# Four layers on eight cores: weight transfers eight chunks ahead from the first attention on, and one wait for gamma alone

## The chip, the cores and the metric

The kernel runs on the 8 cores of one Trainium2 chip. The batch of 16 is split in eight, so each core computes 2 sequences of 128 tokens with a width of 256, with all weights, and no core talks to another. The time is that of the slowest core, in microseconds (us) on the device.

## What is computed

Four blocks, each added to x:

```python
x = x + _L0_xattn_ref(_layernorm(x), ctx, ctx, gamma)        # attention over channels, 8 heads, no weights
x = x + _L0_ffn_ref(_layernorm(x), ...)                      # mixture: 16 experts, top 4, clipped swiglu
x = x + _L1_xattn_ref(_layernorm(x), ctx, ...)               # self and cross attention, fp8-rounded inputs
x = x + _L1_ffn_ref(_layernorm(x), ...)                      # causal attention (16 heads), then 8 experts, top 2
```

In a mixture, each expert's result is `(silu(x @ w1[e]) * (x @ w3[e])) @ w2[e]` (in the first one with clipped gate and up parts), weighted by the router and summed. All weights are float32 in memory.

## The kernel before

The program is a row of stages, each a function that appends instructions to five engine queues: a (`layer0_attention`), b (`moe`, clipped), x (`ContextHeads`, keys and values of ctx, beside and behind b), c (`attention`, cross form), d (`attention`, causal form) and e (`moe` again). Engines run their queues in order and meet through semaphores. `double_norm` is the normalisation ahead of c and d.

**Order of work.** Inside a stage `ticks(steps, stages)` writes the order of one engine: in tick t it calls each function f of the list (lag, f) with t − lag. So what stands earlier in the list, or in an earlier tick, stands ahead in that engine's queue, and whatever it waits for holds up all behind it. Stage a has 16 steps (2 sequences, 8 heads), b has 16 (experts), c 16 (8 groups of heads, 2 sequences), d 8, e 16 (8 experts in halves).

**Weights.** A matrix multiplication with float32 weights is made of bf16 products: a weight is its upper part (rounded to bf16) plus a lower one (what is left). `Weights` keeps 60 chunks in 16 slots of 128 x 1536 for each part. Chunks 0 to 15 are b's, 16 to 19 x's, 20 to 35 c's, 36 to 43 d's, 44 to 59 e's. For a chunk n there are three actions, in this order:

- `load` (L176): POOL issues a transfer that casts the float32 chunk to bf16 in `parts[0]`. It waits until the slot is free (`used`) and until chunk n − 4 is negated.
- `negate` (L184): an ACT instruction writes minus the upper part to `parts[1]`, once the transfer has landed.
- `lower` (L195): POOL issues a transfer that adds the float32 chunk to `parts[1]`, which leaves the lower part. It waits until chunk n is negated and until the lower transfer of chunk n − 4 has landed.

`fetch(n)` is `lower(n)` and then `load(n + LEAD)`, LEAD being 4. PE waits for the lower transfer of the chunk that it needs (`Weights.wait`). In every stage a fetch stands in each tick of POOL's queue, for the chunk that is AHEAD = 4 steps in front of the stage, and ACT's negate in the same tick is for AHEAD + 1. In stage a they begin with its last steps: POOL's `fetch(u)` covers chunk u − 12, ACT's `negate(u)` chunk u − 11, and chunks outside the list are skipped.

**Order around them.** In a, POOL runs in a tick: value copy, square root for a norm, the scaling of the probabilities (L271, two steps back), fetch (four steps back). In b POOL runs fetch(u), then `second_part(u − 1)` (L498, the low part of the hidden values, for which PE's down projection waits). In e it runs fetch(u), then `second_part(u)`; ACT runs `gates(u)` (L535), `first_part(u)` (L543), `negate(u)`; PE runs `project(u)` (L580), `down(u − 1)` (L617). In d POOL runs fetch(u), then `rotate(u)` twice (L1185), which PE's `turn_qk(u)` (L1256) needs; ACT runs concat, value, evacuation of q and k, evacuation of the probabilities, `negate(u)`, exps. Behind b, ACT alternates five evacuations (L808) with four negations and then makes the scaled norms of c (L995).

**Small inputs.** SP issues x, head_mask, ctx, x, ctx, ctxT and then all small tensors, gamma the first of them. DVE's first `update` (u = 3, L323) waits for all small tensors.

## Time and profile before

| | us |
|---|---|
| median of 3 runs | 419.62 (418.57 to 425.46) |
| the profiled execution | 421.47 |
| its span on the slowest core (core 7) | 419.7 |
| spans of the other cores | 415.1 to 419.1 |

| engine | busy us | share of the span |
|---|---|---|
| PE | 356.9 | 85% |
| DVE | 262.9 | 63% |
| ACT | 261.3 | 62% |
| POOL | 206.9 | 49% |

The software queue, which carries the weights, takes 74.5% of the 16 DMA engines' time for 43.0 MB. The granted clock is 0.97 to 0.98 on all cores. A share is a mean over stages with different limits, so each stage has to be read by itself: a is 0 to 51 us, b to about 140, c from there to 273, d to 340, e to the end. PE's busy time includes matmuls on zeros (L102) whose only use is to keep PE active.

### The profile page before, as it was taken

To read this page: it belongs to the slowest core of one execution; us is meant where nothing else is said; L and a number is where in the kernel's file an instruction comes from. 1 tells how busy PE (TensorE), PEld (TensorE's weight loads), DVE (VectorE), ACT (ScalarE), POOL (GpSimd) and SP (SyncE) were. 2 spreads that over 40 slices of the span, in tenths; PEclk is the share of its full clock that TensorE was granted. 3 is DMA by queue.
4 is the path that set the end of the run, shared out by engine and by line. 5 is a ranking of instruction groups with operands and counts; after the bars stand their busy time and mean duration, and the time that the engine had idled before them with its cause. 6 is when DMAs were issued, how large, how long until landed. Compare 5 with 4: busy or idle time off the path is not lost.

```text
span 419.7 us, 7931 instructions; the slowest of 8 cores (415.1 to 419.7 us)
## 1 busy us (share of the span) xinstructions
PE 356.9 (85%) x2720; PEld 276.1 (66%) x2720; DVE 262.9 (63%) x822; ACT 261.3 (62%) x594; POOL 206.9 (49%) x264
## 2 busy tenths in 40 slices
PE   7899788877899815888999997688999979999795
PEld 4566366766686403677888886536776647888684
DVE  4565188778877247779999999865556452223222
ACT  3656675444455475799999997126777626665421
POOL 3747736544556422476657663146454023675422
PEclk9999999999999968899999999989999998999999
DMA  5006999999999995969888985039989224999950
GB/s 86 13 3 91 143 145 151 154 154 153 156 152 159 153 159 78 123 77 121 122 108 104 121 110 64 2 37 130 133 130 114 39 18 63 147 155 157 148 70 25
DMA packets 20951, 44.81 MB, mean 107 GB/s; under 512 B 4384, under 2 KB 5424, under 8 KB 20912
## 3 DMA queue, kind: packets, MB, share of 16 engines
q0 software_dynamic: 17280, 43.00, 74.5%
q1 hardware_dynamic: 3632, 1.31, 1.8%
q8 instruction: 22, 0.36, 0.4%
q14 instruction: 17, 0.14, 0.1%
HBM read 87.03 MB, written 0.26 MB: 208 GB/s over the span
## 4 chain that ended last, share of the span: by engine, by line
PE 28%; issue 19%; DVE 16%; DMA 16%; POOL 14%; ACT 5%; SPq 0%; POOLq 0%; DVEq 0%; ACTq 0%
DMA w_upper<-in_b_w 11%; PE ps L580 6%; POOL ca_rstd L1177 5%; POOL w_lower L195 4%; DVE ca_nq L1434 4%; DMA w_lower<-in_e_w 4%; DVE ca_stats L1408 3%; PE ps L1243 3%; PE ps L617 3%; PE ps L1264 3%; PE ps L370 3%; PE ps L392 2%; PE ps L1301 2%; POOL m_hT L498 2%; DVE ca_y L1473 2%
## 5 line engine op out<-in xcount | busy, mean ns | idle before, releaser
L184 ACT ACTIVATE w_lower<-w_upper 128x1536 bf16<-128x1536 bf16 (+2 forms) x60 | 82.4, 1374 | 47.4 <-DMA w_upper<-in_b_w 28.3
L580 PE MATMUL ps<-m_XT,w_upper 128*128 128x256 bf16 x512 | 87.2, 276 | 14.5 <-DMA w_lower<-in_b_w 11.4
L580 PE MATMUL ps<-m_XT,w_lower 128*128 128x256 bf16 x256 | 70.5, 275 | 0.0
L580 PEld LDWEIGHTS ps<-m_XT,w_upper 128*128 128x128 bf16 x512 | 49.1, 99 | 25.6 <-DMA w_lower<-in_b_w 14.9
L498 POOL TENSOR_TENSOR m_hT<-m_hid,m_hT 128x512 bf16<-128x512 f32 x32 | 41.7, 1302 | 30.3 <-ACT m_hT L543 30.3
L617 PE MATMUL ps<-w_upper,m_hT 128*128 128x256 bf16 x256 | 43.7, 273 | 2.8 <-POOL m_hT L498 2.8
L740 DVE TENSOR_TENSOR m_hid<-ps,m_sig 128x512 f32<-128x512 f32 x16 | 11.1, 692 | 49.2 <-ACT m_sig L535 49.2
L1243 PE MATMUL ps<-w_upper,ct_xs 128*128 128x256 bf16 (+1 forms) x256 | 35.4, 253 | 2.6 <-DVE ct_xs L1022 2.6
L617 PE MATMUL ps<-w_lower,m_hT 128*128 128x256 bf16 x128 | 34.9, 273 | 0.0
L1157 POOL TENSOR_TENSOR ca_prob<-ca_prob,ca_rsum 128x512 f32<-128x512 f32 x16 | 16.8, 1049 | 32.9 <-DVE ca_rsum L1466 32.9
L1177 POOL TENSOR_TENSOR ca_rstd<-ca_var,half 128x6 f32<-128x6 f32 x16 | 22.1, 1379 | 20.7 <-DVE ca_var L1426 20.7
L195 POOL DMA_DIRECT2D w_lower<-in_b_w x16 | 14.4, 902 | 32.4 <-ACT w_lower L184 32.4
L1365 ACT ACTIVATE ca_qk<-ps,cs_hw 128x256 f32<-128x256 f32 (+1 forms) x64 | 27.9, 544 | 2.9 <-PE ps L1256 2.9
L617 PEld LDWEIGHTS ps<-w_upper,m_hT 128*128 128x128 bf16 x256 | 24.8, 98 | 6.9 <-POOL m_hT L498 3.8
L1243 PE MATMUL ps<-w_lower,ct_xs 128*128 128x256 bf16 (+1 forms) x128 | 29.1, 253 | 0.0
L543 ACT ACTIVATE m_hT<-m_hid 128x512 bf16<-128x512 f32 x32 | 20.0, 624 | 12.5 <-DVE m_hid L740 12.2
L1243 PEld LDWEIGHTS ps<-w_upper,ct_xs 128*128 128x128 bf16 x256 | 23.4, 100 | 6.3 <-DVE ct_xs L1022 2.1
L580 PEld LDWEIGHTS ps<-m_XT,w_lower 128*128 128x128 bf16 x256 | 25.3, 99 | 3.2
L1354 ACT ACTIVATE ca_prob<-ps,ca_nmax 128x128 f32<-128x128 f32 x64 | 22.9, 383 | 5.6 <-DVE ca_nmax L1459 5.1
L1185 POOL TENSOR_TENSOR da_nq<-da_ra,da_rb 128x512 f32<-128x512 f32 (+1 forms) x16 | 14.0, 894 | 21.8 <-DVE da_rb L1450 21.8
L732 DVE SCALAR_TENSOR_TENSOR m_hid<-m_hid,m_sig 128x512 f32<-128x512 f32 x16 | 23.3, 1458 | 0.1
L713 DVE TENSOR_SCALAR m_gate<-ps,s_b_bias 128x256 f32<-128x256 f32 x32 | 14.0, 479 | 14.8 <-PE ps L580 14.8
(233 smaller groups left out, 937.0 us busy)
## 6 DMA issues: line engine op xcount, KB each, us to landing
w_upper<-in_b_w POOLq DMA_DIRECT2D x16, 384.0 KB, 17.6
w_lower<-in_b_w POOLq DMA_DIRECT2D x16, 384.0 KB, 16.8
w_upper<-in_e_w POOLq DMA_DIRECT2D x16, 384.0 KB, 8.7
w_lower<-in_e_w POOLq DMA_DIRECT2D x16, 384.0 KB, 10.1
w_upper<-in_c_w POOLq DMA_DIRECT2D x16, 320.0 KB, 12.1
w_lower<-in_c_w POOLq DMA_DIRECT2D x16, 320.0 KB, 6.1
w_upper<-in_d_w POOLq DMA_DIRECT2D x4, 384.0 KB, 7.4
w_lower<-in_d_w POOLq DMA_DIRECT2D x4, 384.0 KB, 6.3
```

Source lines behind the costliest of these rows:

```text
L184: act.activation(self.parts[1][:, s, cols], self.parts[0][:, s, cols], ACT.Copy, scale=-1.0).then_inc(self.negated, 1)
L195: pool.dma_start(self.parts[1][:, s, cols], self.chunks[n], accum_op=ALU.add).then_inc(self.lower_in[r], 16)
L498: pool.tensor_tensor(hT[:, s, 1].rearrange("p f t -> p (f t)"), hid[:, s, :], hT[:, s, 0].rearrange("p f t -> p (f t)"), ALU.subtract).the ...
L543: act.activation(hT[:, s, 0].rearrange("p f t -> p (f t)"), hid[:, s, :], ACT.Copy).then_inc(h_hi, 1)
L580: mm = pe.matmul(GU[:, 2 * (u % 2) + half, blocks(f)], w.part(a, FIRST + u, at, at + P), XT[:, b, ch, :], start=(ch == 0 and (a, b) == PRO ...
L617: mm = pe.matmul(OUT[:, e % 2 * B + t, 0:D], hT[:, u % 2, b, f, t * P:(t + 1) * P], w.part(a, FIRST + u, at, at + D), start=(part == 0 and ...
L732: dve.scalar_tensor_tensor(out=hid[:, s, :], in0=hid[:, s, :], scalar=1.0 - LIMIT, in1=sig[:, s, :], op0=ALU.max, op1=ALU.mult).then_inc(h ...
L1157: eng.tensor_tensor(prob[:, p], prob[:, p], rsum[:, p, :, None].to_broadcast([P, 4, P]), ALU.mult).then_inc(p_ok, 1)
L1177: pool.tensor_tensor(rstd[:, p, :], var[:, p, :], k.half[:, 0:NH], ALU.pow).then_inc(rstd_ok, 1)
L1243: mm = pe.matmul(QKV[:, bank, lo * P:hi * P], tokens(which, xpart, ch, b), weights, start=(ch == 0 and (wpart, xpart) == PRODUCTS[0]), sto ...
L1354: ins = act.activation(prob[:, p, h, :], S[:, h * P:(h + 1) * P], ACT.Exp, bias=nmax[:, p, h:h + 1], scale=-1.0, accum_out=sums[:, p, h:h ...
L1365: ins = act.activation(qk[:, p, a:b, :].rearrange("p h d -> p (h d)"), TQ[:, a // 4, a % 4 * P:(a % 4 + b - a) * P], ACT.Identity, bias=hw ...
```

## The change

The transfers begin at the start of stage a. POOL waits until x and ctx have landed, issues `load(0)`, then loads 1 to 3 in ticks 1 to 3, and `fetch` of chunks 0 to 7 in every second tick of stage a. DVE, no longer ACT, negates chunks 0 to 7 in every second tick of a, three ticks behind, and chunk 8 at the end of stage a; ACT goes on from chunk 9. In b and x the distance is 8 chunks (`BEFORE`) instead of 4. In c, d and e three tables (`LOADS`, `LOWERS`, `NEGATES`) say which chunks each tick loads, lowers and negates; −1 is the time of the stage's norm. `double_norm` gets `w` and issues the entry −1 ahead of its root on POOL. gamma is sent right behind head_mask, and head_mask's semaphore counts both; the wait for all small tensors in `update` goes away.

```diff
-    AHEAD = 4
     LEAD = 4
+    BEFORE = 8
+
+    LOADS = {
+        "c": {**{u: [32 + u] for u in range(4)}, **{u: [27 + u] for u in range(9, 16)}},
+        "d": {-1: [43, 44], 0: [45, 46], 1: [47], 2: [48, 49], 3: [50], 4: [51], 5: [52], 6: [53], 7: [54]},
+        "e": {-1: [55, 56], 0: [57], 1: [58], 2: [59]},
+    }
+    LOWERS = {
+        "c": {**{u: [28 + u] for u in range(8)}, 13: [36], 14: [37], 15: [38]},
+        "d": {-1: [39, 40], 0: [41, 42], 1: [43], 2: [44, 45], 3: [46], 4: [47], 5: [48], 6: [49], 7: [50]},
+        "e": {-1: [51, 52], **{u: [53 + u] for u in range(7)}},
+    }
+    NEGATES = {
+        "c": {**{u: [29 + u] for u in range(7)}, 11: [36], 12: [37], 13: [38], 14: [39], 15: [40]},
+        "d": {0: [41, 42], 1: [43, 44], 2: [45], 3: [46, 47], 4: [48], 5: [49], 6: [50], 7: [51]},
+        "e": {-1: [52], **{u: [53 + u] for u in range(7)}},
+    }
...
+    def negate_on_vector(self, dve, n):
+        s, cols = self.cols(n)
+        dve.wait_ge(self.upper_in[n % self.RING], 16 * (n // self.RING + 1))
+        dve.tensor_scalar(self.parts[1][:, s, cols], self.parts[0][:, s, cols], -1.0, None,
+                          ALU.mult).then_inc(self.negated, 1)
...
+    def planned(self, pool, tag, u):
+
+        for n in self.LOWERS[tag].get(u, ()):
+            self.lower(pool, n)
+        for n in self.LOADS[tag].get(u, ()):
+            self.load(pool, n)
+
+    def negate_planned(self, act, tag, u):
+        for n in self.NEGATES[tag].get(u, ()):
+            self.negate(act, n)
...
+        for b in range(B):
+            pool.wait_ge(x_in[b], 16)
+            pool.wait_ge(ctx_in[b], 16)
+        w.load(pool, 0)
...
         def fetch(u):
-            w.fetch(pool, u - (STEPS - w.AHEAD))
+            if u % 2 == 0:
+                w.fetch(pool, u // 2)
+
+        def load(u):
+            if 1 <= u < w.LEAD:
+                w.load(pool, u)
         later = lambda u: root(u) if u else None
-        ticks(STEPS, [(0, value), (0, later), (2, scale), (4, fetch)])
+        ticks(STEPS, [(0, value), (0, later), (2, scale), (0, load), (4, fetch)])
...
-            if u == 3:
-                dve.wait_ge(k.small_in, k.SMALL)
...
-        ticks(STEPS, [(-1, measure), (-1, query), (0, minimum), (1, reciprocal), (1, cross_scales), (5, update)])
+
+        def negate(u):
+            if u % 2 == 0:
+                w.negate_on_vector(dve, u // 2)
+        ticks(STEPS, [(-1, measure), (-1, query), (0, minimum), (1, reciprocal), (1, cross_scales), (3, negate),
+                      (5, update)])
+        w.negate_on_vector(dve, w.BEFORE)
...
-        ticks(STEPS, [(1, exps), (3, evacuate), (3, negate)])
+        ticks(STEPS, [(1, exps), (3, evacuate)])
...
         def fetch(u):
-            w.fetch(pool, FIRST + u + w.AHEAD)
+            if m.clipped:
+                w.fetch(pool, w.BEFORE + u)
+            else:
+                w.planned(pool, tag, u)
...
         def negate(u):
-            w.negate(act, FIRST + u + w.AHEAD + 1)
+            if m.clipped:
+                w.negate(act, w.BEFORE + u + 1)
+            else:
+                w.negate_planned(act, tag, u)
...
     def fetch(self, pool, i):
-        self.w.fetch(pool, self.FIRST + i + self.w.AHEAD)
+        self.w.fetch(pool, self.FIRST + i + self.w.BEFORE)
```

## Rows read from the trace of the kernel before

**Rows 1.** The page: GB/s of the queue in 40 slices, and the chain by line.
```profile
GB/s 86 13 3 91 143 145 151 154 154 153 156 152 159 153 159 78 123 77 121 122 108 104 121 110 64 2 37 130 133 130 114 39 18 63 147 155 157 148 70 25
...
DMA w_upper<-in_b_w 11%; PE ps L580 6%; POOL ca_rstd L1177 5%; POOL w_lower L195 4%; DVE ca_nq L1434 4%; DMA w_lower<-in_e_w 4%; DVE ca_stats L1408 3%; PE ps L1243 3%; PE ps L617 3%; PE ps L1264 3%; PE ps L370 3%; PE ps L392 2%; PE ps L1301 2%; POOL m_hT L498 2%; DVE ca_y L1473 2%
```

**Rows 2.** Table by stretch: length, busy PE, PEld, DVE, ACT, POOL, clock, DMA share, GB/s.
```profile
11.00:33.00 22.00, 20.92 (x104) 13.04 (x103) 13.49 (x38) 14.19 (x48) 13.65 (x22) 1.00 0.04 5
43.00:48.00 5.00, 4.11 (x22) 1.91 (x20) 0.54 (x2) 4.36 (x9) 4.68 (x8) 1.00 0.99 132
78.00:98.00 20.00, 16.41 (x144) 13.76 (x144) 15.96 (x28) 9.81 (x12) 9.73 (x12) 1.00 1.05 155
345.00:349.00 4.00, 3.83 (x21) 2.75 (x21) 2.75 (x16) 1.70 (x3) 0.00 (x0) 0.57 1.02 154
```

**Rows 3.** Timeline of ACT (start, us, line, operation, idle before and releaser), stages b, c.
```profile
60.47 0.63 ACT L533 ACTIVATE m_sig<-m_gate 128x512 f32<-128x512 f32 x1 [0.26 <-DVE m_gate L713]
...
69.99 1.48 ACT L184 ACTIVATE w_lower<-w_upper 128x1536 bf16<-128x1536 bf16 x1 [2.57 <-DMA w_upper<-in_b_w]
...
131.45 0.63 ACT L533 ACTIVATE m_sig<-m_gate 128x512 f32<-128x512 f32 x1 [0.97 <-DVE m_gate L713]
...
149.22 1.27 ACT L184 ACTIVATE w_lower<-w_upper 128x1280 bf16<-128x1280 bf16 x1 [2.74 <-DMA w_upper<-in_c_w]
...
150.87 1.47 ACT L995 ACTIVATE m_gate<-ps,cs_norm 128x256 bf16<-128x256 f32 x3
```

**Rows 4.** Timelines of POOL and of PE in the first attention.
```profile
8.71 1.25 POOL L259 TENSOR_TENSOR ctx<-ctxT,ctx 128x512 bf16<-128x512 f32 x1 [4.15 <-ACT ctx L334]
...
11.29 1.04 POOL L271 TENSOR_TENSOR a_prob<-a_prob,a_rsum 128x512 f32<-128x512 f32 x1
...
33.21 0.81 POOL L176 DMA_DIRECT2D w_upper<-in_b_w  x1
...
43.32 0.90 POOL L195 DMA_DIRECT2D w_lower<-in_b_w  x1
43.94 0.85 POOL L176 DMA_DIRECT2D w_upper<-in_b_w  x1
...
49.88 1.05 PE L392 MATMUL ps<-a_probT,a_vT 128*32 128x256 f32 x4 [1.56 <-ACT a_probT L350]
```

**Rows 5.** Timeline of DVE: scalings beside POOL's product and alone, and one of bf16.
```profile
19.83 1.10 DVE L300 TENSOR_SCALAR a_qm<-x,a_mv,a_rmask 128x256 f32<-128x256 f32 x1
...
22.06 0.39 DVE L300 TENSOR_SCALAR a_qm<-x,a_mv,a_rmask 128x256 f32<-128x256 f32 x1
...
152.83 0.43 DVE L924 TENSOR_SCALAR m_gate<-m_gate 128x1024 bf16<-128x1024 bf16 x1 [10.56 <-ACT m_gate L995]
```

**Rows 6.** Timelines of ACT, POOL and PE at the head of the causal attention (d).
```profile
282.24 1.05 ACT L184 ACTIVATE w_lower<-w_upper 128x1024 bf16<-128x1024 bf16 x1
...
286.26 1.49 ACT L184 ACTIVATE w_lower<-w_upper 128x1536 bf16<-128x1536 bf16 x1
...
282.86 1.68 POOL L1185 TENSOR_TENSOR da_nq<-da_ra,da_rb 128x512 f32<-128x512 f32 x2 [3.15 <-DVE da_rb L1450]
...
284.87 0.71 PE L1256 MATMUL ps<-ident,da_nq 128*128 128x128 f32 x5
```

**Rows 7.** Timelines of PE, POOL and ACT in the last mixture (e).
```profile
353.00 0.39 PE L617 MATMUL ps<-w_upper,m_hT 128*128 128x256 bf16 x2 [0.76 <-POOL m_hT L498]
...
376.59 0.38 PE L617 MATMUL ps<-w_upper,m_hT 128*128 128x256 bf16 x2
...
378.86 1.15 POOL L498 TENSOR_TENSOR m_hT<-m_hid,m_hT 128x512 bf16<-128x512 f32 x1 [0.89 <-ACT m_hT L543]
...
378.68 1.47 ACT L184 ACTIVATE w_lower<-w_upper 128x1536 bf16<-128x1536 bf16 x1
380.72 0.60 ACT L535 ACTIVATE m_sig<-ps 128x512 f32<-128x512 f32 x1 [0.57 <-PE ps L580]
...
399.94 0.60 ACT L535 ACTIVATE m_sig<-ps 128x512 f32<-128x512 f32 x1 [2.79 <-PE ps L580]
```

More of the change, by code:

```diff
@@ L71, in load_small @@
         self.small_in, self.db_zeroed = self.sem("small_in"), self.sem("db_zeroed")
-        self.first_in, self.SMALL = self.sem("first_in"), 16 * (len(names) - 1)
-        assert names[0] == "head_mask"
+        self.first_in, self.FIRST, self.SMALL = self.sem("first_in"), 16 * 2, 16 * (len(names) - 2)
+        assert names[:2] == ["head_mask", "gamma"]
         self.ctxn = self.sb(self.ctx, "ctxn", [P, B, D])
@@ L82, in _ @@
                 if b == 0:
-                    sp.dma_start(self.small["head_mask"][:], io["head_mask"]).then_inc(self.first_in, 16)
+                    for n in names[:2]:
+                        sp.dma_start(self.small[n][:], io[n]).then_inc(self.first_in, 16)
                 sp.dma_start(self.ctxn[:, b, :], io["ctx"][:, b, :]).then_inc(self.ctx_in[b], 16)
             sp.dma_start(self.ctxT[:], io["ctxT"]).then_inc(self.ctxT_in, 16)
-            for n in names[1:]:
+            for n in names[2:]:
                 if n == "b_db":
@@ L167, in load @@
     def load(self, pool, n):
-        if not 0 <= n < len(self.chunks):
-            return
         r, (s, cols) = n % self.RING, self.cols(n)
@@ L176, in load @@
         pool.dma_start(self.parts[0][:, s, cols], self.chunks[n]).then_inc(self.upper_in[r], 16)
+    def negate_on_vector(self, dve, n):
[3 more added lines that the diff above has]
+                          ALU.mult).then_inc(self.negated, 1)
     def negate(self, act, n):
-        if not 0 <= n < len(self.chunks):
-            return
         s, cols = self.cols(n)
+        if n == self.BEFORE + 1:
+            act.wait_ge(self.negated, n)
         act.wait_ge(self.upper_in[n % self.RING], 16 * (n // self.RING + 1))
@@ L187, in lower @@
     def lower(self, pool, n):
-        if not 0 <= n < len(self.chunks):
-            return
         r, (s, cols) = n % self.RING, self.cols(n)
@@ L294, in query @@
                 dve.wait_ge(rstd_ok, b + 1)
-                dve.wait_ge(k.first_in, 16)
+                dve.wait_ge(k.first_in, k.FIRST)
                 dve.tensor_scalar(rmask[:, :, b], hmask[:], rstd[:, b:b + 1], None, ALU.mult).then_inc(rmask_ok, 1)
@@ L351, in evacuate @@
                            ACT.Copy).then_inc(evac_ok, 1)
-        def negate(u):
-            w.negate(act, u - (STEPS - w.AHEAD - 1))
-        ticks(STEPS, [(1, exps), (3, evacuate), (3, negate)])
+        ticks(STEPS, [(1, exps), (3, evacuate)])
     @block.tensor
@@ L486, in _ @@
             pool.memset(mv[:], 0.0).then_inc(consts, 1)
+            w.planned(pool, tag, -1)
         for g in range(B):
@@ L507, in _ @@
         act.wait_ge(k.small_in, k.SMALL)
+        if rms:
+            w.negate_planned(act, tag, -1)
         act.wait_ge(turned, 1)
@@ L828, in _ @@
                 if f < self.CHUNKS:
-                    w.negate(act, FIRST + f + w.AHEAD + 1)
+                    w.negate(act, FIRST + f + w.BEFORE + 1)
     def after_norm(self):
@@ L838, in fetch, with double_norm @@
     def fetch(self, pool, i):
-        self.w.fetch(pool, self.FIRST + i + self.w.AHEAD)
-def double_norm(k: Kernel, tag, first, second, scope, src_ok, heads=None):
+        self.w.fetch(pool, self.FIRST + i + self.w.BEFORE)
+def double_norm(k: Kernel, w: Weights, tag, first, second, scope, src_ok, heads=None):
     x, ident, ps, block = k.x, k.ident, k.ps, k.block
@@ L867, in _ @@
             heads.fetch(pool, 0)
+        else:
+            w.planned(pool, tag, -1)
         for j in range(1 if first is None else 2):
@@ L984, in __init__ @@
         heads.after_moe()
-        TP, turned, _ = double_norm(k, "c", None, buf.norm, scope, src_ok, heads)
+        TP, turned, _ = double_norm(k, w, "c", None, buf.norm, scope, src_ok, heads)
         heads.after_norm()
@@ L1044, in __init__ @@
         fin_ok, hi_ok, self.lo_ok = k.sems("dt", "fin_ok hi_ok lo_ok")
-        TP, turned, first_norm = double_norm(k, "d", *norms, scope, src_ok)
+        TP, turned, first_norm = double_norm(k, w, "d", *norms, scope, src_ok)
         cols = lambda g: slice(g * P, (g + 1) * P)
@@ L1188, in fetch @@
         def fetch(u):
-            w.fetch(pool, FIRST + u + w.AHEAD)
+            w.planned(pool, tag, u)
         if cross:
@@ L1380, in negate @@
         def negate(u):
-            w.negate(act, FIRST + u + w.AHEAD + 1)
+            w.negate_planned(act, tag, u)
         def concat(u):
```

## The prediction

> **What bounds the kernel now.** I read the page first, then a table by stretch, then the timelines of the engines at each change of stage. The page's chain of waits [rows 1] names no single owner: the transfers of the first mixture's weights (stage b) hold the largest line, and PE, DVE and POOL share the rest. The GB/s line beside it shows where the queue is busy: almost nothing from 10 to 31 us (a slice is 10.5 us), then some 150 in nearly every slice to 157 us, again at about 357 to 399 us, with holes between. The stretches [rows 2] say the same: 5 GB/s in 11 to 33 us, 132 in 43 to 48, 155 in 78 to 98. So stage b is set by the queue. The other stages are not: the cross attention's steady part is DVE's, the causal attention (d) and most of the last mixture (e) are PE's, and in e only four steps wait for weights.
>
> I count the queue's work in units of one 384 KB transfer. A chunk needs an upper and a lower one: 2 units in b, 1.33 in x (256 KB), 1.67 in c (320 KB). The order in the queue is u0 to u3, then l0, u4, l1, u5 and so on, before and after the change, since LEAD stays 4. Up to and with u7 that is 12 units, up to u24 42.3. ACT negates chunk 7 at 69.99 and chunk 24 at 149.22, each as its upper lands [rows 3]: 79.2 us for 30.3 units, 2.61 us each. The first load is issued at 33.21 [rows 4]; I let 1.5 us pass until it flows, an estimate that nearly cancels since it stands on both sides. The first 12 units then take 35.3 us, 2.94 each, because the first four are issued singly and the queue is shallow. At 149.22 ACT is held by the upper of c's chunk, and its next job but one, the scaled norms at 150.87 [rows 3], opens the cross attention.
>
> **The change, first part: the head start.** POOL's first load comes when the low half of ctx is done: 8.71 + 1.25 [rows 4], plus 0.47 for gamma's descriptor put ahead of ctx and ctxT on SP (one more of SP's issues, bounded by 0 and 1 us): 10.4 instead of 33.21, 22.8 us earlier. But ACT's negations also run four chunks further ahead: what it must see landed before the scaled norms is now u28, 49.0 units instead of 42.3. That is 6.7 units or 17.4 us more. 5.4 us remain. The shallow start cost 35.3 − 12 × 2.61 = 4.0 us. Now four loads are issued within some 5 us, so the queue gets deep at once, but it runs beside the first attention, where 43 to 48 us show 132 GB/s against 155 [rows 2]. I take 2.75 us for each of the first 20 units, between 2.61 and 2.94: 2.8 us over the good rate. Gain: 5.4 + 4.0 − 2.8 = **6.5 us**; bounds 9.4 (all at 2.61) and 2.8 (20 at 2.94). u28 lands at about 142.7. The queue never runs dry: when an upper lands, three pairs stand behind it, as before.
>
> Attention itself: two loads (0.6 to 0.8 us each) come ahead of POOL's first product, at 11.29 now [rows 4]; with gamma's 0.5 the first turn is 1.7 to 2.0 us late, after which PE sets the pace again: in 11 to 33 us PE is busy 20.9 of 22 us and POOL 13.7 [rows 2], in which it must now also issue seven loads and four lowers, at 0.6 us from one to the next (43.32 to 43.94 [rows 4]), 6.6 us. It fits, narrowly. ACT loses its negations in the last ticks, where PE waits for it three times, 2.4 us in all (the longest wait 1.56 in [rows 4]). These two cancel. DVE takes nine negations. 1024 columns of bf16 take it 0.43 us [rows 5], so 1536 about 0.6, and no more than ACT's 1.48 for the same chunk [rows 3]; DVE has 8.5 of the 22 us free [rows 2]. The last one, of chunk 8, stands ahead of stage b's moments, and its upper is the 14th unit, due at 50.5 to 53: 0.6 to 3 us. I charge 0 for it: the queue, not the engines, still times b (u24 at about 125.3, where 15 steps at 3.93 us from 60.5 would end at 119.4), so up to 5 us of late start are covered; without that cover they cost themselves. The update's dropped wait frees nothing: the small tensors have landed long before it runs.
>
> In [rows 5] a DVE scaling takes 1.10 us where POOL's product runs beside it and 0.39 where it does not. The Trainium skill, SBUF — State Buffer, Who interferes with whom, says that a VectorE copy or scaling in a two-port mode and a GpSimd instruction exclude each other for their whole length, and that descriptors written by GpSimd wait too; by this rule, which the two durations agree with, the negations moved from ACT to DVE speak against the change; it is what the fourth rival builds on.
>
> **Second part: the order within a tick.** Before, ACT negates a chunk one tick ahead of POOL's lower for it. The new tables give both the same tick in d's ticks 0 to 3 (41 and 42; 43; 45; 46) and in e's ticks 0 to 6 (53 + u). POOL waits in `lower` for that negation, and behind POOL's fetch stands the product that PE needs. This is a new wait.
>
> *Stage d.* Now ACT negates at 282.24, POOL rotates at 282.86, PE turns at 284.87 [rows 6]. After: ACT negates 41 (1.05) and 42 (1.49) to 284.7, 0.3 to wake POOL, lower 42 and loads 45 and 46 (0.6 each) to 286.75, the rotation of 1.68 to 288.4: the turn is 3.6 us late. Tick 1: evacuation to 290.0, ACT negates 43 to 290.95, lower 43 and load 47, rotation 292.4 to 294.1: 4.4 late instead of 289.76. Tick 2: negation of 45 ends at 297.6, one lower, two loads, rotation to 301.3, against 295.87: 5.4 late. Tick 3: rotation done at 307.85, PE there at 308.05 against 302.5: 5.5 late, and PE-bound. From tick 4 the negation is a tick ahead again. **+5.5 us**; bounds 3.6 (only the first shows) and 7.5 (with slow matmuls after the gap).
>
> *Stage e.* A projection ends at 376.59, ACT's negation, right behind its first part, runs at 378.68 for 1.47, POOL's product 378.86 + 1.15, and PE's down projection would be ready 3.4 us after the projection's end; with a step of 3.93 us (2.62 + 1.31) it is not waited for [rows 7]. After: negation ends at 3.56, wake 0.31, lower 0.60, product 1.15: ready after 5.67 us, and 0.56 more where a load follows (ticks 0 to 2). Two steps are in flight, so down(u) is at least down(u−2) + 3.93 + 5.67. Down(0), at 353.00, moves to 355.75. Then 359.7, 365.9, 369.8, 375.5, 379.4, 385.1, and down(7) at 389.0; in the kernel before it is at 380.5. Loss 8.5 us. Gain: the four steps that wait for weights, gates from 380.72 to 399.94, 19.2 against 4 × 3.93 [rows 7], 3.5 us; weights now run nine ahead. From these rounded terms I take 9.0 − 3.5 = **+5.5 us**, with 0.5 for small waits; bounds 3 and 7. Ahead of e's norm POOL has two lowers and two loads, done at about 341.0, when the variance comes at 341.1: nothing.
>
> Stage c: fewer fetches on POOL and no negation in ticks 7 to 10, but DVE is full there, so nothing. The new d and e issues ahead of their norms fill time in which POOL is idle.
>
> **Sum.** −6.5 + 5.5 + 5.5 = +4.5 us. The profiled execution took 421.47 (span 419.7); with +4.5 it would be 426. The median of the runs is 419.62, so the forecast is **424.1 us**.
>
> **Rivals.**
> 1. The same-tick waits cost nothing (the negation is done before POOL needs its queue). Against it: ACT's order puts the negation behind the first part that POOL also needs [rows 7], so it would take slack of 2 us in e, and there is 0.5. Then −6.5 − 3.5: 409.6 us. It decides if PE's down projections stay 3.93 us apart. 0.12.
> 2. Stage b becomes bound by its engines: gates 15 comes at 131.45 now and at 119.4 with 15 steps of 3.93 from 60.47 [rows 3]; gain 12 instead of 6.5, the waits stay: 418.6. Against it: 17.4 us of further transfers. 0.08.
> 3. The head start is lost: loads run at 2.94 or worse, or the attention is stretched so that b starts over 5 us late. Gain 0: 430.6. 0.06.
> 4. DVE's negations and POOL's products and issues hold one another up, 0.7 us each time [rows 5], nine times 6.3, of which b absorbs little because the lowers come late as well: 430. 0.06.
> 5. PE's clock falls in the new gaps of d. The stretch 345 to 349, after PE's waits at a stage's head, has 0.57 [rows 2]: 4 us at 0.57 lose 1.7. Two such places in d: 427.5. 0.08.
>
> The forecast has 0.60, its own range 420 to 429. The range for 8 in 10 is 415 to 431. About 2% is what a measurement of this kernel can tell from no change, 411.2 to 428.0: faster 0.10, within 0.71, slower 0.19.
>
> **What would show it.** Right: first load near 10.5; ACT's last negation ahead of the scaled norms near 143, DMA-released; attention's end within 1.5 us; d's first turn 3 to 4 us behind its projection, with POOL's idle time before `lower` put down to ACT; e's down projections 5 us apart for seven steps, none waiting for DMA. Wrong: POOL not idle before `lower` in e (rival 1), b's ACT not waiting for uppers (rival 2), or an attention over 3 us longer (rivals 3 and 4).

## The result, and the profile after

| | before | after |
|---|---|---|
| median | 421.98 us (4 runs, 418.57 to 425.46) | 432.14 us (4 runs, 431.08 to 432.37) |
| the profiled execution | 421.47 | 431.08 |
| its span | 419.7 (core 7) | 429.3 (core 2) |

The ratio is 1.0264, with a 95% interval of 1.0168 to 1.0359: slower by 10 us. The interval lies above 1 as a whole; whether the loss is more than 2% is open. The forecast was 424.1 with a range up to 431. Of the 8.0 us between 424.1 and 432.14, 2.4 are the level on which the forecast was laid (419.62, the median of three runs; with the fourth it is 421.98), and the rest is the change itself, +10.2 us where +4.5 was forecast. The signs of all its terms were right and the head start came out nearly as worked out, but both losses were larger than their upper bounds. In some executions of any of these kernels one die runs at a lower clock; all times and ratios below leave these out, which leaves one, two, two and four executions of experiments 5, 7, 8 and 6 on the second chip.

Three rows of DVE's timeline part the stages: c ends with the first write of x by L1563, d with the first of h, e with the last of x. After:

```profile
265.43 0.75 DVE L1563 SCALAR_TENSOR_TENSOR x<-ps,cs_proj,x 128x512 f32<-128x512 f32 x1 [1.14 <-PE ps L1353]
...
340.20 0.69 DVE L1566 TENSOR_TENSOR h<-ps,h 128x512 f32<-128x512 f32 x1 [1.58 <-PE ps L1353]
...
425.99 0.88 DVE L810 SCALAR_TENSOR_TENSOR x<-ps,e_route,x 128x256 f32<-128x256 f32 x2 [2.69 <-PE ps L667]
```

In the kernel before the same three rows stand at 273.12, 339.68 and 416.53. All lengths of d and e below are taken between them (from start to start), and for each kernel they are medians over its 8 cores, since single cores of one kernel differ by up to 2 us either way:

| kernel | c ends at | d | e |
|---|---|---|---|
| before | 272.3 | 65.5 | 76.6 |
| after | 264.3 (−8.0) | 74.8 (+9.3) | 85.8 (+9.2) |

The page of the kernel after, GB/s and the chain by line, as in [rows 1]:

```profile
GB/s 87 117 156 159 163 156 154 151 154 158 160 162 155 161 62 123 90 54 45 39 61 50 108 69 99 49 130 156 158 156 125 17 97 108 121 92 49 2 2 24
...
PE ps L630 8%; POOL m_hT L540 5%; DVE ca_nq L1486 4%; POOL w_lower L214 4%; POOL ca_rstd L1229 3%; PE ps L667 3%; POOL w_upper L191 3%; DVE ca_stats L1460 3%; DMA w_upper<-in_c_w 3%; PE ps L1295 3%; DMA w_upper<-in_b_w 2%; PE ps L1353 2%; PE ps L1316 2%; DVE ca_y L1525 2%; ACT w_lower L205 2%
```

The hole at 10 to 31 us is filled, and the transfers of b, 11% of the chain before, are down to 2% (with 3% for those of c). Further on there are two new things: POOL's second part of the hidden values (L540) has risen from 2 to 5%, and the queue has holes in e (97 to 121 GB/s where it had 147 to 157) although PE no longer waits for it there.

ACT's timeline at the turn from b to c, as in [rows 3], and POOL's first load:

```profile
63.90 0.63 ACT L580 ACTIVATE m_sig<-m_gate 128x512 f32<-128x512 f32 x1 [0.26 <-DVE m_gate L763]
...
123.12 0.63 ACT L580 ACTIVATE m_sig<-m_gate 128x512 f32<-128x512 f32 x1 [0.36 <-DVE m_gate L763]
...
141.39 1.27 ACT L205 ACTIVATE w_lower<-w_upper 128x1280 bf16<-128x1280 bf16 x1 [2.45 <-DMA w_upper<-in_c_w]
...
143.04 3.75 ACT L1047 ACTIVATE m_gate<-ps,cs_norm 128x256 bf16<-128x256 f32 x8
```

```profile
9.94 0.80 POOL L191 DMA_DIRECT2D w_upper<-in_b_w  x1
```

Stage b starts 3.4 us later than before (63.90 for 60.47) and its last gates come 8.3 earlier; the negation of chunk 28, released by its transfer, is at 141.39, and the scaled norms at 143.04 instead of 150.87. The table by stretch below has PE busy for 20.00 of 20 us in 78 to 98 (16.41 in [rows 2]): b itself is now set by PE, and the queue sets only what comes behind it, by chunk 28.

The head of d, as in [rows 6]:

```profile
273.47 2.42 ACT L205 ACTIVATE w_lower<-w_upper 128x1024 bf16<-128x1024 bf16 x2
...
276.19 0.87 POOL L214 DMA_DIRECT2D w_lower<-in_d_w  x1 [0.45 <-ACT w_lower L205]
276.74 1.42 POOL L191 DMA_DIRECT2D w_upper<-in_e_w  x2
277.84 2.02 POOL L1237 TENSOR_TENSOR da_nq<-da_ra,da_rb 128x512 f32<-128x512 f32 x2
...
280.00 0.30 PE L1308 MATMUL ps<-ident,da_nq 128*128 128x128 f32 x1 [3.74 <-POOL da_nq L1237]
```

It is the chain that the forecast drew: two negations, a lower, two loads, the rotation, and PE idle for 3.74 us. The same in e, as in [rows 7]:

```profile
351.92 1.47 ACT L205 ACTIVATE w_lower<-w_upper 128x1536 bf16<-128x1536 bf16 x1
...
353.68 0.92 POOL L214 DMA_DIRECT2D w_lower<-in_e_w  x1 [10.66 <-ACT w_lower L205]
354.28 0.89 POOL L191 DMA_DIRECT2D w_upper<-in_e_w  x1
354.84 1.51 POOL L540 TENSOR_TENSOR m_hT<-m_hid,m_hT 128x512 bf16<-128x512 f32 x1
...
356.41 0.61 PE L667 MATMUL ps<-w_upper,m_hT 128*128 128x256 bf16 x2 [3.87 <-POOL m_hT L540]
...
369.71 0.39 PE L667 MATMUL ps<-w_upper,m_hT 128*128 128x256 bf16 x2 [2.45 <-POOL m_hT L540]
...
379.63 0.39 PE L667 MATMUL ps<-w_upper,m_hT 128*128 128x256 bf16 x2 [1.89 <-POOL m_hT L540]
```

One more gap of 1.89 us follows at 389.55. PE's first product behind the long gap takes 0.61 us where the others take 0.39. The table by stretch (length, busy PE, PEld, DVE, ACT, POOL, clock, DMA share, GB/s) says why:

```profile
11.00:33.00 22.00, 19.35 (x95) 11.92 (x93) 16.92 (x39) 13.53 (x44) 18.22 (x30) 1.00 1.00 139
78.00:98.00 20.00, 20.00 (x185) 17.71 (x183) 17.34 (x37) 11.82 (x15) 11.57 (x13) 1.00 1.06 156
...
279.00:283.00 4.00, 2.15 (x10) 1.72 (x11) 0.00 (x0) 1.92 (x4) 0.85 (x2) 0.66 0.81 87
283.00:287.00 4.00, 4.00 (x15) 2.23 (x15) 0.69 (x1) 2.67 (x9) 3.91 (x5) 0.50 1.07 167
353.00:357.00 4.00, 0.59 (x3) 0.43 (x4) 0.69 (x1) 2.87 (x4) 2.74 (x4) 0.80 0.22 17
357.00:361.00 4.00, 4.00 (x21) 2.86 (x19) 0.00 (x0) 0.00 (x0) 2.54 (x3) 0.50 1.05 158
361.00:365.00 4.00, 4.00 (x33) 3.34 (x32) 0.69 (x1) 0.88 (x2) 0.00 (x0) 0.85 1.04 118
```

Behind each of the two long gaps PE's granted clock is at 0.50, the lower of its two levels (1.2 of 2.4 GHz), for over 4 us. It does its work there in more time, beside having been idle. The clock falls at the head of e too, ahead of the gap (0.64 at 344 to 348 on this core), on 7 of the 8 cores, and on 2 of the 8 in the kernel before, where [rows 2] has it; on a core with this fall, e's first down projection comes 1.3 to 1.7 us later than on one without. The waits table of 340 to 426 us (waiting engine and line, what for, us in total, times, longest) has the cause itself at the top of POOL's waits:

```profile
POOL w_lower L214 <- ACT w_lower L205: 42.0, 8, 12.6
...
PE ps L667 <- POOL m_hT L540: 12.1, 5, 3.9
```

In the kernel before, the first of these read 9.5 us in 11 times, and the last 2.8 us in 2. POOL's longest wait, 12.6 us, is not part of the loss: it stays in experiment 2, where the loss of e is gone. No line in which PE waits for DMA is left in e.

### The profile page after: what moved, and what is told of

The parts are those of the page before. It is cut to its first block, busy times and chain, and to the rows that moved or that the text cites. A ratio compares the mean times of both kernels' runs of the same rounds, so it can differ in the third digit from the quotient of the medians.

```text
span 429.3 us, 7933 instructions; the slowest of 8 cores (426.0 to 429.3 us)
## 1 busy us (share of the span) xinstructions
PE 364.8 (85%) x2720; PEld 281.7 (66%) x2720; DVE 273.7 (64%) x831; ACT 250.7 (58%) x585; POOL 208.5 (49%) x264
## 4 chain that ended last, share of the span: by engine, by line
PE 25%; issue 23%; DVE 20%; POOL 18%; ACT 8%; DMA 6%; POOLq 0%; DVEq 0%; ACTq 0%
PE ps L630 8%; POOL m_hT L540 5%; DVE ca_nq L1486 4%; POOL w_lower L214 4%; POOL ca_rstd L1229 3%; PE ps L667 3%; POOL w_upper L191 3%; DVE ca_stats L1460 3%; DMA w_upper<-in_c_w 3%; PE ps L1295 3%; DMA w_upper<-in_b_w 2%; PE ps L1353 2%; PE ps L1316 2%; DVE ca_y L1525 2%; ACT w_lower L205 2%
## 5 line engine op out<-in xcount | busy, mean ns | idle before, releaser
L630 PE MATMUL ps<-m_XT,w_upper 128*128 128x256 bf16 x512 | 89.9, 281 | 0.3 <-DVE m_XT L721 0.3
L205 ACT ACTIVATE w_lower<-w_upper 128x1536 bf16<-128x1536 bf16 (+2 forms) x51 | 68.6, 1352 | 26.3 <-DMA w_upper<-in_c_w 15.9
L630 PE MATMUL ps<-m_XT,w_lower 128*128 128x256 bf16 x256 | 71.8, 281 | 0.0
L630 PEld LDWEIGHTS ps<-m_XT,w_upper 128*128 128x128 bf16 x512 | 51.5, 101 | 8.5 <-DVE m_XT L721 1.0
L540 POOL TENSOR_TENSOR m_hT<-m_hid,m_hT 128x512 bf16<-128x512 f32 x32 | 43.1, 1348 | 26.2 <-ACT m_hT L590 26.2
L214 POOL DMA_DIRECT2D w_lower<-in_e_w x16 | 15.3, 957 | 50.6 <-ACT w_lower L205 50.6
L1295 PE MATMUL ps<-w_upper,ct_xs 128*128 128x256 bf16 (+1 forms) x256 | 37.4, 262 | 2.3 <-DVE ct_xs L1074 2.3
L1209 POOL TENSOR_TENSOR ca_prob<-ca_prob,ca_rsum 128x512 f32<-128x512 f32 x16 | 16.8, 1050 | 33.1 <-DVE ca_rsum L1518 33.1
L1295 PE MATMUL ps<-w_lower,ct_xs 128*128 128x256 bf16 (+1 forms) x128 | 30.4, 261 | 0.0
L582 ACT ACTIVATE m_sig<-ps 128x512 f32<-128x512 f32 x16 | 9.5, 596 | 33.8 <-PE ps L630 33.8
L1406 ACT ACTIVATE ca_prob<-ps,ca_nmax 128x128 f32<-128x128 f32 x64 | 22.8, 380 | 7.3 <-DVE ca_nmax L1511 7.2
L1486 DVE TENSOR_SCALAR ca_nq<-ca_qs,ca_mv,ca_rstd 128x128 f32<-128x128 f32 x64 | 17.9, 343 | 6.6 <-POOL ca_rstd L1229 5.7
```

Of the source, the lines that this page charges most:

```text
L205: act.activation(self.parts[1][:, s, cols], self.parts[0][:, s, cols], ACT.Copy, scale=-1.0).then_inc(self.negated, 1)
L214: pool.dma_start(self.parts[1][:, s, cols], self.chunks[n], accum_op=ALU.add).then_inc(self.lower_in[r], 16)
L540: pool.tensor_tensor(hT[:, s, 1].rearrange("p f t -> p (f t)"), hid[:, s, :], hT[:, s, 0].rearrange("p f t -> p (f t)"), ALU.subtract).the ...
L630: mm = pe.matmul(GU[:, 2 * (u % 2) + half, blocks(f)], w.part(a, FIRST + u, at, at + P), XT[:, b, ch, :], start=(ch == 0 and (a, b) == PRO ...
L1209: eng.tensor_tensor(prob[:, p], prob[:, p], rsum[:, p, :, None].to_broadcast([P, 4, P]), ALU.mult).then_inc(p_ok, 1)
L1295: mm = pe.matmul(QKV[:, bank, lo * P:hi * P], tokens(which, xpart, ch, b), weights, start=(ch == 0 and (wpart, xpart) == PRODUCTS[0]), sto ...
```

## The experiments

Theory A: what the change loses is all in the order of ACT's negations and POOL's lowers in d and e (a lower in the same tick as its negation holds up POOL, and PE behind it), and a part of it is PE's clock behind the gaps. Theory B: the transfers or the engines lose it in another way (contention, DVE's negations, the queue), and the same-tick waits only show.

### 1. The negation a tick ahead, in d alone

```diff
-        "d": {0: [41, 42], 1: [43, 44], 2: [45], 3: [46, 47], 4: [48], ...},
+        "d": {-1: [41, 42], 0: [43], 1: [44, 45], 2: [46], 3: [47], 4: [48], ...},
...
             act.wait_ge(k.small_in, k.SMALL)
+            w.negate_planned(act, "d", -1)
```

> The changed kernel with one thing different: in stage d each chunk is negated one tick ahead of the tick in which POOL lowers it (41 and 42 ahead of the stage's norm). Theory A (POOL's lower waits for ACT's negation of the same tick, and the product behind it is late): stage d loses all it lost against the kernel before, 8.2 us, so 424 us against 432.1, and POOL's idle time before its lowers in d, released by ACT, is gone. Theory B (it is the number of issues at the head of d, two lowers and two loads instead of one and one): at most 3 us come back, 429 us, since the issues stay where they are.

Measured: 429.38 us, 1.016 of the kernel before (1.0106 to 1.0214). d takes 71.2 us, so 3.6 of its 9.3 came back, and e is as slow as before the edit (86.2). The gap at d's head is gone, but the edit has put a wait of its own in its place. ACT's timeline and PE's:

```profile
283.89 1.48 ACT L205 ACTIVATE w_lower<-w_upper 128x1536 bf16<-128x1536 bf16 x1 [3.00 <-DMA w_upper<-in_e_w]
```

```profile
287.76 1.12 PE L1328 MATMUL ps<-ident,da_prob 128*128 128x128 f32 x4 [4.16 <-DVE da_prob L1210]
```

Chunk 45 was asked for one tick before ACT is to negate it; ACT stands 3.00 us at the transfer, the exponentials behind it are late, and PE waits 4.16 us. A producer can be too early as well as too late. So the time alone, 429, is also what theory B had forecast in the text above. What decides is the head of d: in the kernel after, PE's first turn comes 14.6 us behind c's end, here 10.7 us (core 0), as in the kernel before (core 1), and the two lowers and two loads still stand there. It was not their number.

### 2. The negation a tick ahead, in e alone

```diff
-        "e": {-1: [52], **{u: [53 + u] for u in range(7)}},
+        "e": {-1: [52, 53], **{u: [54 + u] for u in range(6)}},
```

> The changed kernel with one thing different: in stage e each chunk is negated one tick ahead of POOL's lower for it (52 and 53 ahead of the norm). Theory A: stage e is then bound by PE at 3.93 us a step from first to last and takes 12.4 us less than in the changed kernel (8.9 of loss against the kernel before, and its 3.5 us of waits for weights too), 419.7 us. Theory B (the weights of e, or POOL's issues in e, are late for another reason): under 6 us come back, 426 us or more, and PE waits for DMA or for POOL in e all the same.

Measured: 421.78 us, 0.998 (0.9947 to 1.0013). e takes 73.2 us for 85.8, and all intervals between gates from the fourth on are 3.93 us. So the same-tick waits cost e 12.6 us, and the head start of the weights gives e 76.6 − 73.2 = 3.4. Moving the seven negations of e by one tick makes up for the whole of the change's loss.

### 3. Both

> Both edits together. Theory A: the parts add up, 8.2 + 12.4 = 20.6 us less than the changed kernel, 411.5 us, about 9 us below the kernel before, of which some 7.7 are the head start of the transfers and the rest e's waits for weights. Theory B: 423 us or more.

Measured: 417.38 us, 0.9894 (0.9838 to 0.9949). d 71.1, e 73.3: the two edits add. Of the 5.9 us above the 411.5 expected, 4.5 are d, which was expected to give back 8.2 and gives 3.7 because of the new wait of experiment 1.

### 4. The two long gaps filled with products of zeros

The order is that of the kernel after; PE multiplies zeros where it waits at the head of d and at e's first down projection. Nothing of the computation changes.

```diff
         def turn_qk(u):
+            if not cross and u == 0:
+                k.keep_clock(pe, 16)
...
         def down(u):
...
+            if rms and u == 0:
+                k.keep_clock(pe, 17)
             pe.wait_ge(h_lo, u + 1)
```

> The changed kernel with its order as it is, but PE multiplies zeros in its two longest new gaps (16 products of 512 columns ahead of the first turn in d, 17 ahead of the first down projection in e, about as long as the gaps). Nothing that PE waits for comes sooner. Theory A2 (the part of the loss that the forecast had not counted is PE's clock, granted at 0.50 in the 4 us after either gap): the granted clock stays 1.0 there and about 3 us come back in d and 3 us in e, 426 us. Theory B2 (the clock is no cause, the chain through ACT and POOL is simply longer than counted): 432 us, or a little more.

Measured: 428.77 us, 1.0147 (1.0088 to 1.0206). d 73.1 (−1.7), e 81.7 (−4.1). The table by stretch:

```profile
279.00:283.00 4.00, 2.85 (x19) 1.76 (x18) 0.00 (x0) 1.72 (x4) 1.36 (x2) 1.00 0.79 86
283.00:287.00 4.00, 3.05 (x22) 2.02 (x22) 1.72 (x4) 3.03 (x10) 3.71 (x5) 1.00 1.03 150
353.00:357.00 4.00, 3.79 (x33) 2.90 (x31) 0.00 (x0) 1.10 (x1) 2.52 (x4) 1.00 0.90 108
357.00:361.00 4.00, 4.00 (x38) 3.35 (x36) 0.69 (x1) 2.21 (x3) 0.93 (x1) 1.00 1.08 144
365.00:369.00 4.00, 4.00 (x24) 2.95 (x23) 0.00 (x0) 0.49 (x1) 2.06 (x2) 0.58 1.03 147
```

The clock stays at 1.00 where it fell to 0.50; on the slowest core, shown here, it falls later instead, to 0.58 at 365, behind a wait of 2.29 us, and e takes 83.3 there (83.2 to 83.3 on three cores of the eight, 81.7 on the others). Not all of e's 4.1 us belongs to its gap. From e's first down projection to its end the kernel after takes 69.6 us, this one 66.8 on six cores: 2.8 us are the clock behind the gap. The other 1.3 us are the fall at e's head, which stands ahead of the filling in e and is seen on one core here instead of seven; that the filling did this is not shown. So of the change's 18.5 us in d and e, 4.5 are PE's clock behind the two gaps, and filling leaves the waits themselves.

### 5. Both edits, with d's transfers in step

The lines taken out are those of experiment 3.

```diff
-    LOADS   "d": {..., 1: [47], 2: [48, 49], 3: [50], ...},
+    LOADS   "d": {..., 1: [47], 2: [48], 3: [49, 50], ...},
-    LOWERS  "d": {..., 2: [44, 45], 3: [46], ...},
+    LOWERS  "d": {..., 2: [44], 3: [45, 46], ...},
-    NEGATES "d": {-1: [41, 42], 0: [43], 1: [44, 45], 2: [46], ...},
+    NEGATES "d": {-1: [41, 42], 0: [43], 1: [44], 2: [45, 46], ...},
```

> The changed kernel with ACT's negations in d and e a tick ahead of POOL's lowers, and with the order of ACT's negations and the loads in d mended so that ACT does not wait for a transfer in tick 1 of d (in the variant before it, ACT waited 3.00 us there for a load and PE then 4.16 us for DVE). Theory A (the same-tick wait was the whole loss of d and e): d takes 66.6 us as in the kernel before, e 73.3, the norms of c start at 143, and the slowest core ends at about 412 to 413 us. Rival B (d has another loss besides the order, such as the queue or the clock): d stays at 70 to 71 us and the time at 417.

> The variant with the mended d once more, beside the three below on one chip. Theory A (the same-tick wait and the clock after its gaps were all that the change lost): d takes 66.6 to 67.1 us, e 72 to 73.3, and the time is 408 to 412 us.

Measured on a second chip: 408.91 us in one execution, beside 425.63 for the kernel before, at a clock of 0.94 on most cores where the execution profiled before has 0.97 to 0.98. A ratio of the two would flatter the new kernel; experiments 6, 7 and 8 were on this chip too, and are read by the lengths of their stages. Measured again on a third chip: 414.62 us beside 422.43, 0.9806 (0.9776 to 0.9837), above the 408 to 412 expected. d takes 66.9 us and e 72.7, and of d's 9.3 us 7.9 have come back. Of the other 1.4, 1.3 are a wait that this order brings itself. ACT now negates two chunks in tick 2, its exponentials come late, and PE waits for DVE's probabilities. ACT and PE of core 6:

```profile
283.53 2.85 ACT L205 ACTIVATE w_lower<-w_upper 128x1536 bf16<-128x1536 bf16 x2
```

```profile
288.77 0.66 PE L1328 MATMUL ps<-ident,da_prob 128*128 128x128 f32 x4 [1.08 <-DVE da_prob L1210]
```

The kernel before has no such wait there, and in it (core 1) the fourth turn comes 28.3 us behind c's end, here 29.6. On core 3, the slowest, the second of the two negations also waits for its transfer, as in experiment 1:

```profile
289.72 1.48 ACT L205 ACTIVATE w_lower<-w_upper 128x1536 bf16<-128x1536 bf16 x1 [1.34 <-DMA w_upper<-in_e_w]
```

```profile
293.59 1.01 PE L1328 MATMUL ps<-ident,da_prob 128*128 128x128 f32 x4 [2.53 <-DVE da_prob L1210]
```

There the clock is 0.72 at 292 to 296, and d takes 69.8 us. Theory A holds: the order of a few negations and transfers, with nothing else changed, turns 1.026 into 0.981.

### 6. The same-tick wait put into the kernel before

```diff
         def negate(u):
-            w.negate(act, FIRST + u + w.AHEAD + 1)
+            w.negate(act, FIRST + u + w.AHEAD + (1 if m.clipped else 0))
```

In e alone ACT negates the chunk that POOL lowers in the same tick; the order of POOL's issues stays as it is. (A second line, not shown, leaves out d's last negation, which is now e's first.)

> The kernel before with one edit: in e, ACT negates a chunk in the same tick in which POOL lowers it, rather than a tick ahead. Theory A (the same-tick wait by itself makes e longer, without any change of the transfers' start): e grows from 76.9 us to about 91, by 1.0 to 1.2 us for each of its 12 such ticks and by 2 more for the clock after the first gap; the time is about 436 us. Rival B (the wait costs nothing by itself, it needs the other edits to show): e stays at 77 and the time at 422.

Measured: 434.36 us beside 425.63; 1.0218 (1.0192 to 1.0243). e grows from 76.6 to 92.1 us, 15.5 us, and d stays (65.6). The waits of e (337 to 430 us):

```profile
POOL w_lower L195 <- ACT w_lower L184: 41.0, 12, 9.3
...
PE ps L617 <- POOL m_hT L498: 17.9, 7, 3.9
```

This is the mechanism by itself, without head start, DVE negations or tables: 12 blocked ticks, 41.0 us of POOL's waiting, 17.9 of PE's for 2.8 before.

### 7. The negations ahead of c's scaled norms moved behind them

From experiment 5, four negations (25 to 28) stand behind the scaled norms of c.

```diff
                 self.evacuate(act, f)
-                if f < self.CHUNKS:
-                    w.negate(act, FIRST + f + w.BEFORE + 1)
...
                 heads.evacuate(act, f)
+            for n in (25, 26):
+                w.negate(act, n)
...
                 ins.then_inc(xs_hi, 1)
+            for n in (27, 28):
+                w.negate(act, n)
```

> The variant with the mended d, and ACT's four negations of chunks 25 to 28 moved from ahead of the scaled norms of c to behind them. Theory A (c's start hangs on the negation of chunk 28, and so on the queue): the norms of c start some 7 us earlier, at 136 rather than 143 us, and the time is about 405 us if nothing later takes it back. Rival B (the end of b's own gates and of the down products sets c's start, or the queue's lead is then missing in c or d): at most 2 us, 410 to 413.

Measured: 409.21 and 409.75 us, against 408.91 for experiment 5 on the same chip: no gain, where about 405 was expected. Timelines of ACT, POOL and PE of core 0:

```profile
130.46 3.76 ACT L1045 ACTIVATE m_gate<-ps,cs_norm 128x256 bf16<-128x256 f32 x8 [1.14 <-PE ps L960]
...
135.51 2.49 ACT L205 ACTIVATE w_lower<-w_upper 128x1280 bf16<-128x1280 bf16 x2
```

```profile
137.14 0.90 POOL L214 DMA_DIRECT2D w_lower<-in_c_w  x1 [8.05 <-ACT w_lower L205]
...
145.02 0.86 POOL L214 DMA_DIRECT2D w_lower<-in_c_w  x1 [4.95 <-ACT w_lower L205]
```

```profile
147.07 0.59 PE L1256 MATMUL ps<-ca_zeros 128*128 128x512 bf16 x1 [12.82 <-POOL ca_zeros L1219]
```

The norms do start some 10 us earlier (140.77 on core 0 of experiment 8, on the same chip), so the negation of chunk 28 did hold them. But the 13.0 us come back as POOL's waits for the negations, in `lower`, ahead of the zeros that c's first product needs. c ends at 263.9; on the same chip it ends at 262.8 in experiment 8, and at 262.5 to 263.6 on cores 0 to 3 of experiment 5. The forecast's "u28 opens c" was right of the kernel as it stands, and it is not the last gate: one row further stands the same pair of ACT and POOL again.

### 8. DVE's nine negations given to ACT

From experiment 5. ACT's wait for DVE's negations, ahead of chunk 9, goes with them.

```diff
-        ticks(STEPS, [(-1, measure), ..., (3, negate), (5, update)])
-        w.negate_on_vector(dve, w.BEFORE)
+        ticks(STEPS, [(-1, measure), ..., (5, update)])
...
-        ticks(STEPS, [(1, exps), (3, evacuate)])
+        ticks(STEPS, [(1, exps), (3, evacuate), (3, negate)])
+        w.negate(act, w.BEFORE)
```

> The variant with the mended d, and the nine negations of chunks 0 to 8 done by ACT in the first attention rather than by DVE. Theory A (what DVE's negations cost the first attention is covered by the queue-bound pace of b): the attention ends 1 to 3 us earlier or later, the scaled norms of c start at 143 us all the same, and the time is within 1 us of the variant with the mended d (412 to 413). Rival B (DVE and POOL holding each other up in the attention carries through to the end): 2 to 4 us faster, 409 to 411.

Measured: 408.24 and 408.00 us, against 408.91. c ends at 262.8, d 66.8, e 72.3. It is the fastest kernel on this chip, by 0.8 us to experiment 5; with a single time of that, a gain below 1 us is not shown, and the 2 to 4 us of rival B did not come.

### 9. The wait for all small inputs put back

From experiment 5, `dve.wait_ge(k.small_in, k.SMALL)` stands in the first update again.

> The variant with the mended d, with the wait for all small inputs put back into the fourth update of x in the first attention, as the kernel before had it. Theory A (that edit is worth nothing, the small inputs are there long before): within 1 us of the variant without it. Rival B (the wait holds DVE in the first attention, and the transfers behind it): 2 us or more slower.

Measured: 413.86 us, 0.9784 (0.9752 to 0.9815), against 414.62 and 0.9806 without it. The intervals overlap: no effect of the edit is seen. gamma's place ahead of ctx was not tried alone.

### 10 and 11. One blocked tick, and the same with its gap filled

From experiment 5. In 10, the negation of chunk 53 is back in e's first tick; 11 has 17 products of zeros besides, at the place of experiment 4.

```diff
-        "e": {-1: [52, 53], **{u: [54 + u] for u in range(6)}},
+        "e": {-1: [52], 0: [53, 54], **{u: [54 + u] for u in range(1, 6)}},
```

> The variant with the mended d, with the negation of one chunk (53) put back from the head of e into its first tick, so that a single tick of e is blocked. Theory A (a blocked first tick costs its gap on PE and a stretch of PE's clock at the lower level behind it): a gap of 3.3 to 3.9 us in e, then 0.50 of the clock for some 4 us and 0.80 or so beside it, and e longer by 5.5 to 6.5 us than the variant's (10.07 less 4.15 at the second gate of the changed kernel), of which 2.5 to 3 us are the clock's. Rival B (the gap alone counts): e is longer by 3.3 to 3.9 us.

> The one above, with 17 products of zeros on PE ahead of the down products for which it waits there, so that PE is busy in the gap and its clock should stay up; nothing of the computation changes. Theory A: the clock stays at 1.00 behind the gap and e is 2.5 to 3 us shorter than in the one above. Rival B (the gap alone counts, or the filling itself takes as long as it saves): within 1 us of the one above.

Measured: 418.79 us, 0.9914 (0.9884 to 0.9944), and 415.27 us, 0.9826 (0.9799 to 0.9852). e takes 72.7 us in experiment 5, 77.9 in 10 and 75.8 in 11. In 10, PE's timeline and the table by stretch:

```profile
351.36 0.61 PE L667 MATMUL ps<-w_upper,m_hT 128*128 128x256 bf16 x2 [3.88 <-POOL m_hT L540]
```

```profile
347.00:351.00 4.00, 0.48 (x5) 0.18 (x2) 0.69 (x1) 3.24 (x4) 2.37 (x4) 0.82 0.21 10
351.00:355.00 4.00, 3.64 (x18) 2.59 (x19) 0.00 (x0) 1.94 (x2) 4.00 (x6) 0.50 0.95 139
```

and in 11:

```profile
346.28 3.83 PE L103 MATMUL ps<-still 128*128 128x512 bf16 x17
...
350.33 0.39 PE L669 MATMUL ps<-w_upper,m_hT 128*128 128x256 bf16 x2 [0.22 <-POOL m_hT L540]
```

```profile
346.00:350.00 4.00, 4.00 (x22) 1.82 (x19) 0.69 (x1) 3.24 (x4) 2.40 (x4) 1.00 0.00 0
350.00:354.00 4.00, 3.78 (x35) 3.29 (x35) 0.00 (x0) 1.91 (x2) 4.00 (x6) 1.00 1.00 131
```

One chunk negated a tick late costs 5.2 us of e by the medians. The gap is 3.88 us, of which 0.76 stood there in experiment 5, so some 3.1 are new; the filled version, which waits just as long, is 2.1 us shorter. The fall of the clock at e's head, on four cores in 10, four in 11 and three in 5, blurs these medians. From the first down projection on, which stands behind that fall, 11 takes 60.0 us on most cores and 10 takes 62.4 to 62.9 on five cores and 61.7 on three: the clock costs 2.4 to 2.9 us and 1.7. So one gap of nearly 4 us costs from half to nine tenths of its new length again through the clock. The forecast of 5.5 to 6.5 for experiment 10 was a little high.

## Why the prediction was wrong, point by point

**The head start (−6.5): right.** The first load came at 9.94 (forecast 10.4), the negation of chunk 28 at 141.39, released by its transfer (u28 forecast at 142.7), the norms 7.8 us earlier; c ends 8.0 us earlier over all cores. That is 1.5 more than forecast, but within what one execution tells: in experiments 1 to 5, 10 and 11, in which nothing ahead of d is changed, c ends at 265.7 to 267.6, which is 4.7 to 6.6 us before the 272.3 of the kernel before; and in experiment 6, which is the kernel before up to e, c ends at 270.3. The rate beside the attention was 139 GB/s in 11 to 33 us and 165 in 43 to 48, where [rows 2] had 132 in the latter. That u24 to u28 is a debt of 17.4 us, which takes most of the 22.8 us away, was the step that kept the gain from being read as 20 us.

**The attention cancels: nearly.** Its last update of x comes 1.5 us later (52.45 for 50.97), b's moments 1.9 (53.45 for 51.56), b's first gates 3.4. What covers this is not b's pace: b was forecast to stay with the queue, and it is PE that sets it now (busy for 59.0 of the 60 us from 64 to 124, where before it waited 11.4 us in this stage for the lower transfers). It is covered since chunk 28 still holds ACT behind b. Experiments 8 and 9 say the same of DVE's negations and of the dropped wait.

**Stage c, nothing: right.** 122.4 us between the norms and c's end, and 122.3 before.

**Stage d (+5.5, bounds 3.6 to 7.5): the size was wrong.** It was 9.3. The waits for ACT's negation, worked out tick by tick, were there, the first with 3.74 us for a forecast of 3.6. But 1.7 us of the 9.3 are the clock, which the forecast put at nothing, and 7.6 remain with the clock kept up (experiment 4) where it had 5.5. The term that was too small is POOL's rotation. It was taken at the 1.68 us of [rows 6] in all four ticks; in the kernel after it takes 2.02, 1.99, 2.52 and 2.54, together some 2.4 us more. The third of them:

```profile
293.07 2.52 POOL L1237 TENSOR_TENSOR da_nq<-da_ra,da_rb 128x512 f32<-128x512 f32 x2
```

Beside it DVE's product of the probabilities (L1209) takes 1.92 us, and 0.69 a tick earlier and later. In the kernel before the rotation takes 1.68 to 1.76 us in seven of the eight ticks and 2.12 in the last. That its new place beside DVE's work stretches it is read from these rows and was not tried.

**Stage e (+5.5 = 9.0 − 3.5, bounds 3 to 7): the size was wrong, in one of its two terms.** The gain was right: 3.4 (experiment 2), or 3.7 to 4.2 over cores that are alike at e's head. The loss was 12.6, not 9.0. PE's gaps add up to what was forecast: 3.1 new at the first, 2.45, 1.89 and 1.89 at the next, 9.3 together. What lacked is the clock, 2.8 us behind the first gap. These are 12.1; the other 0.5 us I have not traced.

**So the step that failed** is the one that took a stall of PE as its own length alone. The forecast had the row for it ([rows 2]: 0.57 at 345 to 349, behind a wait at a stage's head), made a rival of it with 0.08, at two places of d, and gave e none, though it had just worked out a wait of 2.75 us beyond the old one there. The clock behind the two gaps took 4.5 of the 18.5 us lost in d and e. The waits of d took 2.1 more than forecast, by the rotation's length, and the fall at e's head some 1.3, since it is on seven cores instead of two. With these in the sum, −6.5 + 9.3 + 9.6 = +12.4, against −8.0 + 9.3 + 9.2 = +10.5 by the stages and +10.2 by the medians; the difference is mostly that c ended 1.5 us earlier in this execution than forecast.

**The rivals.** 1 (same-tick waits cost nothing) fell by experiments 2 and 6. 2 (b bound by its engines) was right of b, where PE is busy for 59.0 of 60 us, and wrong of the gain of 12: ACT still waits 2.45 us for the upper of c's chunk behind b, and the queue sets the start of c. 3 fell with the head start. 4: in the timeline of DVE after, a negation takes 0.54 us alone and up to 2.50 beside POOL's products:

```profile
32.48 0.54 DVE L196 TENSOR_SCALAR w_lower<-w_upper 128x1536 bf16<-128x1536 bf16 x1
35.25 2.50 DVE L196 TENSOR_SCALAR w_lower<-w_upper 128x1536 bf16<-128x1536 bf16 x1
```

The Trainium skill, SBUF — State Buffer, Who interferes with whom, says that a scaling in a two-port mode and a GpSimd instruction shut each other out for the whole length of the one that came first; these rows agree with it. So does the scaling at 22.06 in [rows 5], which the forecast took to run alone: POOL's product of 1.13 us starts beside it at 22.22, and it is the scaling, being first, that keeps its 0.39 us. But the price, some 4.5 us over four of the nine negations (0.86, 1.54, 2.50 and 1.79 for 0.54), fell into a stage whose end is covered, as the runs without them show. 5 named the mechanism and had, at 1.7 us a place, the price that d showed in all for its one long gap, but left out e, where it costs most.

## What to carry to other kernels

In an engine's queue, whatever waits for another engine's product belongs one tick behind it, not in the same tick: here that one tick is 12.6 us in a stage of 73, though POOL is busy half the time. Keep the producer of data from memory at a distance from its load as well, or the wait moves to the transfer (experiments 1 and 5). When a piece of work is moved in time, look at what it will now run beside: the rotation that comes late took up to 2.54 us for 1.68. And when a stall of PE is priced, look up in the rows what its clock did behind the like ones, on several cores: here a stall that lowers it costs half to nine tenths more than its length, and that part comes back for a few products of zeros.
